# Linear attention in a vision tower: sub-chunks of 32 tokens on tiles of 32, and another order of the products in a period

## The diff under test

Scores are taken for sub-chunks of 32 tokens. A score product has 64 rows and 32 columns of weights, a value product 32 rows and 64 columns; both have 128 moving columns, in place of 64 by 64 weights and 256 columns. The score and value products are twice as many, each of half the columns. The running state is kept for every 32 tokens, so the state products (32 rows each) and the additions of GpSimd double, and inter has twice the products of half the columns. The half periods are gone: scores of period m+1, states of m+2 and values of m stand one behind the other at the end of period m. Scores share banks 0 and 1 with the queries; values get four banks, one for each batch and half of a chunk. Outputs, residual and variance of a period come one period later than before. One of the four query evictions goes from ScalarE to VectorE, and the last values eviction back. Token rows are transposed within their own half of the rows. The extra work hooked into the attention (logits, gates, biases) begins a period later.

```diff
-HOOK = 10
+HOOK = 11
+GROUPS = [slice(32 * g, 32 * g + 32) for g in range(4)]
...
-        q_bank, p_bank, w_bank = (0, 1), (2, 3), (4, 5)
+        q_bank, p_bank, w_bank = (0, 1), (0, 1), ((2, 3), (4, 5))
...
             def add_states(m):
...
+                if c:
+                    pool.wait_ge(in_mm, 2 * (m - PAIRS) + 2)
+                    nc.gpsimd.tensor_copy(g_sb[:, p, 0, 0, :], g_next[:, p, :]).then_inc(g_own, 1)
+                    done += 1
+                states = st_sb[:, :, :, :].rearrange("p k q d -> p (k q) d")
+                for k in range(2 * KC if c + 1 < NCG else 2 * KC - 1):
+                    if c + k:
+                        pool.wait_ge(g_own, done)
+                    dst = g_sb[:, p, k + 1, 0, :] if k + 1 < 2 * KC else g_next[:, p, :]
+                    nc.gpsimd.tensor_tensor(dst, g_sb[:, p, k, 0, :], states[:, k, :], ALU.add).then_inc(g_own, 1)
+                    done += 1
...
+            def queries(m):                                   # VectorE
+                dve.wait_ge(q_mm, 4 * m + 4)
+                if m >= 2:
+                    dve.wait_ge(w_mm, 4 * m - 4)
+                nc.vector.tensor_copy(q_sb[:, m % 2, 1, 2:4, :],
+                                      bank[q_bank[1]][:, :].rearrange("p (a t) -> p a t", a=2)).then_inc(q_dve, 1)
...
+            def scores(m):                                    # TensorE
...
+                for k in range(KC):
                     for j in range(2):
+                        for par in range(2):
+                            t0 = CH * k + SUB * par
+                            for h2 in range(2):
+                                last = mm(bank[p_bank[h2]][GROUPS[2 * j + par], 128 * k:128 * k + 128].rearrange(
+                                              "p (h t) -> p h t", h=HP),
+                                          s_t[ROWS[h2], 2 * p + j, GT * c + t0:GT * c + t0 + SUB],
+                                          q_sb[ROWS[h2], m % 2, j, :, t0:t0 + SUB])
...
             def inter(m, xx):
...
+                for k in range(2 * xx, 2 * xx + 2):
+                    for par in range(2):
...
+                        for j in range(2):
+                            for h2 in range(2):
+                                last = mm(bank[w_bank[j][par]][ROWS[h2 ^ j], 128 * k:128 * k + 128].rearrange(
+                                              "p (h t) -> p h t", h=HP),
+                                          g_sb[ROWS[h2], p, 2 * k + par, h2 ^ j, :],
+                                          q_sb[ROWS[h2], m % 2, j, :, t0:t0 + SUB], start=first, stop=False)
...
+            def values(m):
+                pe.wait_ge(o_done, 2 * m + 2)
+                pe.wait_ge(in_mm, 2 * m + 2)
+                for k in range(KC):
+                    at = slice(128 * k, 128 * k + 128)
                     for j in range(2):
+                        for par in range(2):
+                            keys = GROUPS[2 * j + par]
+                            for h2 in range(2):
+                                last = mm(bank[w_bank[j][par]][ROWS[h2 ^ j], at], s_tok[keys, m % 4, k, :],
+                                          o_sb[keys, m % 2, h2, at], start=False)
...
             def state(m):
...
                 for k in range(KC):
                     for j in range(2):
+                        for par in range(2):
+                            keys = s_tok[GROUPS[2 * j + par], m % 4, k, :]
+                            last = mm(bank[r_bank[par]][ROWS[j], GT + D * k:GT + D * k + D], keys, keys)
...
             # TensorE's order in a period
-                queries(m + 1, 0)
-                inter(m, 0)
-                scores(m, 1)
-                values(m, 0)
-                queries(m + 1, 1)
...
-                if m >= 1:
-                    outputs(m - 1)
-                    residual(m - 1)
-                if 1 <= m < NG - 2:
-                    state(m + 2)
...
-                inter(m, 1)
-                scores(m + 1, 0)
-                values(m, 1)
-                if m >= 1:
-                    variance(m - 1)
-                if 1 <= m < NG - 3:
-                    token_rows(m + 3)
+                if m >= 2:
+                    outputs(m - 2)
...
+                queries(m + 1, 0)
+                if m >= 2:
+                    residual(m - 2)
+                if m + 3 < NG:
+                    token_rows(m + 3)
+                inter(m, 0)
+                queries(m + 1, 1)
+                inter(m, 1)
+                if m >= 2:
+                    variance(m - 2)
+                scores(m + 1)
+                if m + 2 < NG:
+                    state(m + 2)
+                values(m)
...
             # VectorE's order in a period
+                if m >= 3:
+                    normalize(m - 3)
...
+                if m + 3 < NG:
+                    token_rows(m + 3)
+                if m >= 2:
+                    sum_rows(m - 2)
                 if m + 1 < NG:
-                    mask_scores(m + 1, 0)
+                    queries(m + 1)
+                if m + 2 < NG:
+                    states(m + 2)
+                if m + 1 < NG:
+                    mask_scores(m + 1)
...
             # ScalarE's order in a period
+                if m >= 1:
+                    values(m - 1, 0)
+                    values(m - 1, 1)
...
+                if m + 1 < NG:
+                    queries(m + 1, 0)
+                if 2 <= m < NG - 1:
+                    square(m - 2)
+                if m + 1 < NG:
+                    queries(m + 1, 1)
...
+                if m >= 2:
+                    root(m - 2)
```

More of the change, by code:

```diff
@@ L88, in build @@
         wbo_t = sb("wbo_t", [128, NTOK])
+        with ExitStack() as behind:
+            w2_nat = sb("w2_nat", [128, EXP, D], into=behind)
+            wo_nat = sb("wo_nat", [128, EP, D], into=behind)
+            wo_mean = sb("wo_mean", [128, EP], into=behind)
+            wr_nat = sb("wr_nat", [128, EXP], into=behind)
+            bo_nat = sb("bo_nat", [EXP, D], into=behind)
+            bo_mean = sb("bo_mean", [EXP, 1], into=behind)
+            bb = sb("bb", [128, 10 * EP], into=behind)
         h1 = sb("h1", [128, 2, 2, FT])
@@ L276, in add_states @@
                 pool.wait_ge(state_done, m + 1)
[L277 to L287, removed]
+                done = adds_through(m - 1)
+                if c:
[9 more added lines that the diff above has]
+                    done += 1
+                pool.wait_ge(g_own, adds_through(m))
+                first = 0 if c else 1
                 for half in range(2):
@@ L378, in queries @@
             def queries(m, xx):
-                a = 2 * m + xx
-                for j in range(2):
-                    act.wait_ge(q_mm, 2 * a + j + 1)
+                for j in range(2 - xx):
+                    act.wait_ge(q_mm, 4 * m + 2 * xx + j + 1)
                     if m >= 2:
@@ L386, in queries, with values @@
                                          bank[q_bank[j]][:, :].rearrange("p (a t) -> p a t", a=2),
[L387 to L393, removed]
+                                         ACT.Copy).then_inc(q_act, 1)
+            def values(m, j):
+                for par in range(2):
+                    act.wait_ge(w_mm, 4 * m + 2 * j + par + 1)
                     if m >= 2:
                         act.wait_ge(r_mm, m - 1)
-                    dst = w_t[:, m % 2, j, :, 128 * xx:128 * xx + 128].rearrange("p h (k t) -> p k h t", k=2)
-                    nc.scalar.activation(dst, bank[w_bank[j]][:, :].rearrange("p (k h t) -> p k h t", k=2, h=HP),
+                    dst = w_t[:, m % 2, j, :, :].rearrange("p h (k q t) -> p q k h t", k=KC, q=2)[:, par]
+                    nc.scalar.activation(dst, bank[w_bank[j][par]][:, :].rearrange("p (k h t) -> p k h t", k=KC, h=HP),
                                          ACT.Copy).then_inc(w_done, 1)
@@ L465, in _ @@
                 if m == HOOK + 1:
+                    exponent(0)
                     nc.scalar.activation(root_first[:, :], eps_ln[:, :], ACT.Sqrt)
-                if m >= 1:
[L469 to L472, removed]
-                    values(m, 1)
-                if m >= 1:
-                    root(m - 1)
+                if m == NG - 1:
+                    square(m - 2)
+                if m >= 2:
+                    root(m - 2)
             def out_square(n):
@@ L492, in out_root @@
                                      scale=1.0 / D).then_inc(std2_done, 1)
+            values(NG - 1, 0)
             values(NG - 1, 1)
-            hidden1(1)
+            square(NG - 2)
+            hidden1(1, (0,))
+            root(NG - 2)
+            hidden1(1, (1,))
             hidden1(2)
@@ L641, in _ @@
             tokens(3)
+            queries(0)
+            states(0)
             tokens(4)
-            states(0)
             token_rows(1)
@@ L702, in output_biases @@
                                         ALU.add).then_inc(bo_done, 1)
[L704 to L711, removed]
```

(150 more changed lines are left out.)

146 lines of the change are left out of this document (54 added, 92 removed).

## The computation

```python
h = _L0_tok_ref(x, L0_tok_W)                       # (8 batches, 1024 tokens, 64)
# attention of h
qs    = einsum('bti,hij->bhtj', s, Q)              # queries, 8 heads
Omega = einsum('bhtj,buj->bhtu', qs, s) * tril     # scores, causal mask, no softmax
es    = einsum('hij,buj->bhui', E, s)
r     = einsum('bhtu,bhui->bti', Omega, es)
h = _layernorm(h + r)
h = _layernorm(h + _L0_ffn_ref(h, ...))
```

## Where the time went without the edit

| | before |
|---|---|
| median of 3 runs | 321.03 us |
| the profiled execution | 320.71 us |
| its span | 318.8 us |
| granted TensorE clock, mean | 0.996 |
| PE busy | 311.4 us (98%), 5397 instructions |
| weight loads (PEld) | 244.1 us (77%) |
| VectorE (DVE) | 209.1 us (66%) |
| ScalarE (ACT) | 164.0 us (51%) |
| GpSimd (POOL) | 57.3 us (18%) |
| chain that ended last | PE 96% |

### Profiler output for the unedited kernel

One profiled execution on the slowest core, in us unless ns is written; L12 is line 12 of the kernel. 1 busy time (PEld: TensorE's weight loads), 2 busy tenths in 40 slices (PEclk: granted clock), 3 DMA queues, 4 the chain that ended last, 5 costly groups with the idle time before them and its releaser, 6 DMA issues.

```text
span 318.8 us, 12313 instructions
## 1 busy us (share of the span) xinstructions
PE 311.4 (98%) x5397; PEld 244.1 (77%) x5397; DVE 209.1 (66%) x365; ACT 164.0 (51%) x299; POOL 57.3 (18%) x131
## 2 busy tenths in 40 slices
PE   8999999999999999999999999899999999999994
PEld 6688998876999888898878898697554655677752
DVE  2144338637576677666686677546898768787885
ACT  3044473345644564544544845455748658556731
POOL 0000002404222333221332212200401101100100
PEclk9999999999999999999999999999999999999998
DMA  7999992010000000000000004100000051110112
GB/s 283 377 365 411 368 415 102 3 36 2 4 2 2 5 2 2 6 2 2 2 4 2 4 2 118 22 2 2 2 2 0 3 144 59 34 35 2 35 35 66
DMA packets 7913, 23.64 MB, mean 74 GB/s; under 512 B 1525, under 2 KB 4125, under 8 KB 6837
## 3 DMA queue, kind: packets, MB, share of 16 engines
q1 hardware_dynamic: 6820, 21.72, 18.8%
q10 hardware_dynamic: 1040, 1.14, 1.1%
HBM read 20.73 MB, written 2.13 MB: 72 GB/s over the span
## 4 chain that ended last, share of the span: by engine, by line
PE 96%; DVE 2%; issue 1%; ACT 1%
PE bank L840 96%; DVE o_sb L591 1%; DVE o_ln L832 0%; ACT w_t L398 0%; ACT h L421 0%; PE bank L1308 0%; DVE warm L527 0%; DVE o_ln L780 0%; DVE y_sb L814 0%; ACT sqf L517 0%; DVE rstd L829 0%; ACT ex L426 0%; DVE var L824 0%; DVE rstd L775 0%; PE bank L1082 0%
## 5 line engine op out<-in xcount | busy, mean ns | idle before, releaser
L840 PE MATMUL bank<-x_sb,a_w 64*64 64x256 f32 (+1 forms) x1024 | 57.2, 371 | 0.0
L398 ACT ACTIVATE w_t<-bank 128x512 f32<-128x512 f32 x63 | 34.3, 595 | 43.1 <-PE bank L840 43.1
L840 PEld LDWEIGHTS bank<-x_sb,a_w 64*64 64x64 f32 x1024 | 46.7, 133 | 8.2 <-issue 0.3
L749 DVE SCALAR_TENSOR_TENSOR h2w<-bank,nb,w_bc 128x512 f32<-128x512 f32 x64 | 44.8, 745 | 7.9 <-PE bank L840 7.4
L591 DVE TENSOR_TENSOR o_sb<-bank,dup 128x512 f32<-128x512 f32 x64 | 41.1, 683 | 9.4 <-PE bank L840 9.1
L840 PE MATMUL bank<-h,w_s 64*64 64x512 f32 x256 | 39.0, 595 | 0.3 <-ACT h L421 0.3
L544 DVE COPY s_t<-bank 64x256 f32<-64x256 f32 x32 | 19.4, 606 | 29.9 <-PE bank L840 29.6
L373 ACT ACTIVATE s_t<-bank 64x256 f32<-64x256 f32 x32 | 19.8, 618 | 37.1 <-PE bank L840 36.8
L840 PE MATMUL bank<-x_t,w_s 64*64 64x512 f32 x256 | 38.3, 592 | 0.0
L285 POOL TENSOR_TENSOR g_sb<-g_sb,st_sb 128x64 f32<-128x64 f32 x60 | 19.2, 320 | 105.1 <-DVE st_sb L563 38.9
L421 ACT ACTIVATE h<-bank,scb 128x512 f32<-128x512 f32 x32 | 24.9, 777 | 25.2 <-PE bank L840 25.1
(11 more groups left out here) (119 smaller groups left out, 407.6 us busy)
## 6 DMA issues: line engine op xcount, KB each, us to landing
x_sb<-in_x SPq DMA_DIRECT2D x8, 1152.0 KB, 9.3
x_sb<-in_x SPq DMA_DIRECT2D x8, 896.0 KB, 14.3
w_bc<-w_dram SPq DMA_DIRECT2D x4, 512.0 KB, 6.9
result<-o_ln SPq DMA_DIRECT2D x7, 256.0 KB, 2.2
wg<-in_L_tok_W SPq DMA_DIRECT2D x1, 306.0 KB
e_nat<-in_L_attn_E ACTq DMA_DIRECT2D x2, 128.0 KB, 12.4
g_bc<-in_L_ffn_g ACTq DMA_DIRECT2D x1, 256.0 KB, 15.5
s_bc<-in_L_ffn_v ACTq DMA_DIRECT2D x1, 256.0 KB, 18.1
```

Of the source, the lines that this page charges most:

```text
L398: nc.scalar.activation(dst, bank[w_bank[j]][:, :].rearrange("p (k h t) -> p k h t", k=2, h=HP), ACT.Copy).then_inc(w_done, 1)
L749: nc.vector.scalar_tensor_tensor(h2w[:, n % 2, j, ep, :], bank[z2_bank(s, j)][:, :], nb2[:, ep:ep + 1], w_bc[:, ep, cols], ALU.max, ALU.mu ...
L840: return nc.tensor.matmul(o, lhs_t, rhs, start=start, stop=stop, skip_group_check=True)
```

## A guess before measuring

TensorE was taken to bound the kernel: 321 - 19 (scores and values) + 2 (states and lost overlap) + 3 (waits) = 307 us. Range 299 to 320 us in 8 cases of 10; faster by over 1% 0.78.

## On the chip

The kernel now needs 3.2% more time.

| | before | after |
|---|---|---|
| median | 321.14 us (4 runs, 319.16 to 322.97) | 331.31 us (4 runs, 329.76 to 333.03) |
| ratio to before | | 1.032, 95% interval 1.023 to 1.041: slower |
| span of the profiled execution | 318.8 us | 328.0 us |
| PE busy, matmuls | 311.4 us (98%), 5397 | 309.7 us (94%), 7189 |
| DVE / ACT / POOL busy | 209.1 / 164.0 / 57.3 us | 207.3 / 159.0 / 88.3 us |

A forecast was written before the change was run, and what follows sets the result against it.

The forecast's parts named there:

- TensorE bounds the kernel, and eight small tiles overlap: Attention: TensorE busy 10.00 of 10.00 us; scores and values each 64 instructions at 17.5 ns, 1.12 us a stage.
- the forecast's 19: Scores and values: 0.6 us less for each of the two stages, in 16 periods: 19 us off.
- The rival named in advance: Scores and values: no eight-deep overlap, 27 ns an instruction, 1.72 us a stage: 326 us; slower by over 1% given 0.11.
- the other costs of TensorE: Doubled states (0.56 us), and residual, token rows and variance losing overlap: about +0.15 us a period, 2 us.
- its allowance for waits: Attention periods: late queries or sums may hold scores by 0.1 to 0.3 us a period, 3 us.
- Front and feed-forward stay: Parts outside the attention periods: no change in time.
- The forecast's 0.1 to 0.3 us a period for late evictions: Scores: late queries or sums, with ScalarE's square between two evictions, may hold them 0.1 to 0.3 us a period, 3 us.

The follow-up runs named there:

- the control: Kernel before with 30 tiny products of unchanged 64 by 64 weights, one ahead of each half stage of queries from period 1 on: 321.24 us, 1.0011.
- the other order: Changed kernel reordered: outputs one period after their values, in halves around scores; values behind inter; sums behind states; exponential behind values evictions: 339.79 us, 1.058.
- the shifted kernel: Changed kernel with 32 more tiny products (128 instructions, half a block) ahead of the first weights, nothing else: 338.08 us, 1.053.

## Review

### Why the prediction was wrong

The kernel became slower, 331.3 us against 321.1, where 307 was forecast.

The main cause: smaller tiles save 1.1 us a period on scores and values, and the period gives all of it back between the products. Changes of tile shape, at which TensorE runs empty, the variance without the products that it ran among, and longer states cost some 0.7 us; and TensorE waits for its own instructions in every second period, 0.46 us in the mean. The period takes 9.69 us against 9.64 before, and the pauses at the two ends of the attention make the kernel slower.

- **TensorE bounds the kernel, and eight small tiles overlap.** Right. 64 instructions of scores take 1.09 us where 1.12 was forecast. Over the run scores and values together need 36.4 us of starts in place of 55.6, without pauses: 19 us, the forecast's 19. In a single period it is 1.10 us in place of the forecast 1.2, as values take 1.27 us with the change of shape behind them.
- **The rival named in advance, that small tiles don't overlap eight deep, was not what happened.** It came near in its time (326 us) for a reason that did not occur; that its time is near is luck.
- **The forecast gave the other costs of TensorE 2 us; this is the step that failed first.** It priced every product and nothing between products. The new shapes (64 by 32 for scores, 32 by 64 for states and values, 64 by 64 for the rest) make three changes a period, and TensorE runs empty at each: the next shape starts 0.306 us after the last start of 256 columns, 0.20 us after one of 128. That is 0.70 us a period between starts. A tiny product of another shape, put 30 times into the kernel before, cost 5.75 us more than the same product in the same shape, 0.19 us for each pair of changes. A period without a pause took 9.23 us, not 8.6. Scores and values save 1.10 us there (3.46 to 2.36), but the variance takes 0.58 us in place of 0.07, the states 0.51 in place of 0.41, and the rest 0.08 more, where the forecast had 0.15 for all of it. Of the variance's 0.58 us, 0.31 is the gap at the change; the rest are steps that the token rows no longer fill.
- **That instructions arrive in time was taken for granted.** A period has about 640 instructions of TensorE in place of some 400, and 320 of them in the last 2.9 us of a period (scores, states and values). They come in blocks of 256. Where a whole block falls into this dense stretch it is used in 2.1 to 2.4 us, and TensorE then paused until 3.0 to 3.7 us after its start, for want of the next: 1.05 to 1.45 us in every second period, four times, and 0.56 us the fifth. With half a block of instructions added at the front and nothing else, the pauses moved to the other periods (107.6, 127.3, 146.7 and 186.5 us, where they had stood at 97.4, 117.5, 137.1 and 156.6). The kernel before uses a block in about 6 us and has no such pause in its periods; it has one of 1.3 us, while the transfer of the gates holds a block back.
- **So the saving of a period was eaten where it was made.** This is the main cause of the missing gain: of the 24 us between forecast and result some 15 lie here (16 periods of 9.69 us, where the forecast with its allowance for waits comes to 8.8; an estimate), in periods of 9.2 and 10.0 to 10.2 us in turn, 9.69 us in the mean, against 9.64 us before.
- **"Front and feed-forward stay" failed, and makes the kernel slower rather than equal.** Single pauses of TensorE stand at the filling of the longer pipeline: 1.28 us at 58.5 us and 2.2 us at 72.6 us, the latter for evictions of the last patches, and 1.36 us at 80.5 us for masked scores. In the period with the gates' exponential two table loads of 1.28 us each held TensorE for 2.5 us, and behind that the clock was at its lower level, 1.2 GHz, for 3.4 us. Together some 9 us: 7.4 us of pauses, and an estimated 1.7 us for 3.4 us at half the clock. The kernel before has 0.6 us at 76.6 and the 1.3 us at 201.5 us, so some 7 us are new. This list is read from the trace; it was not taken apart run by run. The one that was tried, the exponential moved later, gave nothing: 331.1 us, since a pause for late instructions and the fall of the clock came up behind it instead.
- **The forecast's 0.1 to 0.3 us a period for late evictions was the wrong name for a real gap.** With the values put between the evictions and the scores, scores still started 0.306 us behind the variance's last start. The evictions had ended 1.6 us earlier (131.40 and 133.04 us). What looked like a wait was the change of shape.

A change of order doesn't save it easily. With long products set between the short ones the pauses for instructions nearly went, but there were six changes of shape a period (1.46 us of gaps in place of 0.70), and the period took 10.1 us: 339.8 us in all. Open is how the single price of a change in this kernel splits from the rest, as the control was measured in the kernel before (0.19 us a pair there, 0.70 us between starts for three here).

### What to carry to other kernels

Price the seams, not only the products: count how often TensorE's tile shape changes in a period, and put everything of one shape together, before splitting products into smaller tiles. Then divide the instructions of the densest stretch by 256 and compare with the time in which a block is used here before it pauses (about 3 us); halving the columns doubles this rate, even if each product becomes cheaper. Where a pause has no releaser in the profile, count the instructions up to its end: the pauses for instructions here all ended at the same place of a block, though the profile put one of them down to VectorE. Then shift the instructions by half a block: if the pause moves, it is the supply of instructions.

### What the runs showed of the hardware

- A change of tile shape costs by the columns of the product ahead of it: 0.306, 0.20 and 0.147 us from start to start behind 256, 128 and 64 columns. The same pair of tiny instructions without it costs nothing that can be measured (1.0011, interval 0.9975 to 1.0046).
- On eight tiles, instructions of 128 columns follow one another in 17 ns, with weights of 64 by 32 as with 32 by 64, as short ones did on four tiles (17.5 ns).
- A large transfer can hold the instructions back: while a transfer of gates ran at 115 GB/s and a DMA share of 0.48, a block of instructions was 5.4 us late, and TensorE stood for 5.7 us. The same transfer made a block 5.3 us late in the kernel before (1.3 us of pause), 2.7 us in the changed kernel (0.6), 4.7 with the exponential moved later (2.4) and 4.3 in the other order (2.9). Shifting the program by 128 instructions made 338.1 us out of 331.3, with no other work.
- The granted clock fell to its lower level for 3.4 or 6.8 us late in the attention, each time close to a pause of TensorE: at 197.5 us behind one of 2.5 us in the changed kernel, at 213.5 behind 2.4 us with the exponential later, at 218.3 behind 2.9 us in the other order, and at 213.4 within the 5.9 us of the shifted kernel. In the run with the values moved ahead it fell behind two shorter ones, 1.0 and 1.3 us. No such pause brought it each time: the clock stayed up behind 2.5 us at 195.5 us of the shifted kernel, behind 2.2 us at 72.6 us of the changed one, and behind a pause of 1.3 us in most periods of the run with the values ahead.
